# Mask rows copied by VectorE and expert weights requested along the stages, in a vision block with a mixture of experts

**Profile.** One profiled execution on the slowest core, in us unless ns is written; L12 is line 12 of the kernel. 1 busy time (PEld: TensorE's weight loads), 2 busy tenths in 40 slices (PEclk: granted clock), 3 DMA queues, 4 the chain that ended last, 5 costly groups with the idle time before them and its releaser, 6 DMA issues.

```text
span 277.4 us, 8148 instructions
## 1 busy us (share of the span) xinstructions
PE 228.2 (82%) x2880; PEld 202.9 (73%) x2881; DVE 143.5 (52%) x496; ACT 142.2 (51%) x414; POOL 85.4 (31%) x93
## 2 busy tenths in 40 slices
PE   6699899789999899686155999999999999999100
PEld 6688679669987688665153989999999999999100
DVE  3136998656889997567840142423342424241154
ACT  1056676534576587334023666666666666664004
POOL 5000072013175451034730033333333324242423
PEclk9599999959999999686566899999999999999755
DMA  6843299900011899200372023231313131322273
GB/s 172 271 135 128 68 282 239 216 3 2 0 62 67 228 324 247 62 4 0 109 254 61 1 33 57 32 59 30 59 30 59 30 59 30 59 32 28 30 227 113
DMA packets 23928, 27.07 MB, mean 98 GB/s; under 512 B 3577, under 2 KB 19963, under 8 KB 23900
## 3 DMA queue, kind: packets, MB, share of 16 engines
q1 hardware_dynamic: 17638, 21.41, 27.9%
q0 software_dynamic: 4080, 3.97, 9.7%
q10 hardware_dynamic: 2182, 1.31, 1.5%
HBM read 19.00 MB, written 7.68 MB: 96 GB/s over the span
## 4 chain that ended last, share of the span: by engine, by line
PE 69%; DVE 10%; DMA 8%; issue 5%; ACT 3%; POOL 3%; SPq 1%; DVEq 0%; ACTq 0%
PE ps L1027 17%; PE ps L1015 11%; PE ps L1019 7%; PE ps L874 6%; PE ps L904 5%; PE ps L965 4%; PE ps L933 3%; PE ps L879 3%; PE ps L919 3%; DMA sb_xin<-patches 3%; POOL rows_in L428 2%; PE ps L952 2%; PE ps L901 2%; PE ps L943 2%; DMA sb_qk<-rows_in 2%
## 5 line engine op out<-in xcount | busy, mean ns | idle before, releaser
L447 POOL DMA_INDIRECT acc<-sb_xin,sb_tok_g x23 | 36.6, 1591 | 82.3 <-DVE sb_xin L797 82.3
L553 ACT ACTIVATE sb_big<-ps,sb_b1s 128x128 f32<-128x128 f32 x138 | 38.2, 376 | 27.0 <-PE ps L1019 27.0
L1027 PE MATMUL ps<-sb_w2s,sb_big 128*128 x276 | 50.8, 334 | 0.0
L1027 PEld LDWEIGHTS ps<-sb_w2s,sb_big 128*128 128x128 f32 x276 | 44.2, 190 | 2.8
L1015 PE MATMUL ps<-sb_qk,sb_big 128*128 128x128 f32 x276 | 36.0, 282 | 0.4 <-ACT sb_qk L545 0.4
L407 POOL TENSOR_TENSOR sb_rstd<-sb_ve,sb_minus_half 128x2 f32<-128x2 f32 (+1 forms) x16 | 10.4, 651 | 83.1 <-DVE sb_ve L659 83.1
L1015 PEld LDWEIGHTS ps<-sb_qk,sb_big 128*128 128x128 f32 x276 | 33.9, 198 | 0.9 <-issue 0.9
L792 DVE TENSOR_SCALAR sb_tok_g<-sb_qk,sb_cst 128x1 int32 x23 | 4.9, 214 | 52.4 <-PE ps L1027 52.4
L784 DVE COPY sb_big<-sb_w1s 128x1152 f32 x23 | 18.1, 788 | 24.7 <-issue 12.4
L615 DVE TENSOR_SCALAR sb_big<-sb_qk,sb_cst 96x256 f32<-96x256 f32 x64 | 19.6, 365 | 8.3 <-ACT sb_qk L485 8.1
L874 PE MATMUL ps<-sb_wtok,sb_xin 128*128 128x192 f32 x96 | 19.8, 363 | 3.6 <-DMA sb_xin<-patches 3.6
(11 more groups left out here) (137 smaller groups left out, 377.7 us busy)
## 6 DMA issues: line engine op xcount, KB each, us to landing
sb_w2s<-w SPq DMA_DIRECT2D x8, 576.0 KB, 7.0
sb_xin<-patches SPq DMA_DIRECT2D x7, 384.0 KB, 5.8
sb_qk<-rows_in SPq DMA_DIRECT2D x23, 104.0 KB, 1.9
sb_w1s<-w SPq DMA_DIRECT2D x8, 288.0 KB, 5.7
sb_w1s<-w SPq DMA_DIRECT2D x24, 96.0 KB, 5.7
acc<-sb_empty SPq DMA_DIRECT2D x1, 1152.0 KB, 8.4
sb_b2s<-b SPq DMA_DIRECT2D x1, 768.0 KB, 6.9
acc<-sb_xr SPq DMA_DIRECT2D x1, 768.0 KB, 4.0
```

Of the source, the lines that this page charges most:

```text
L447: nc.gpsimd.indirect_dma_start(out=acc, out_offset=bass.IndirectOffsetOnAxis(ap=tok_g[:, b], axis=0), in_=yb[:, b], in_offset=None, comput ...
L553: ins = nc.scalar.activation(hid[:, b, m], up_bank(b, m), ACT.Gelu, bias=b1s[:, bass.ds(e, 1), m:m + 1].rearrange("p o n -> p (o n)"))
L1027: ins = mm(ps[:, 6 + b, 0:D], hid[:, b, m], w2s[:, bass.ds(e, 1), m].rearrange("p o n -> p (o n)"), start=(m == 0), stop=(m == MH - 1))
```

**Old kernel.**

| what | value |
|---|---|
| time, median of three | 276.31 us |
| the profiled execution: its time, its span | 279.28 us, 277.4 us |
| TensorE, VectorE, ScalarE, GpSimd busy | 82%, 52%, 51%, 31% of the span |
| TensorE busy in 16 to 34, 34 to 56, 56 to 90, 90 to 117 us | 16.71, 20.11, 31.98, 23.42 us |
| share of the DMA engines' time in these four stretches | 0.31, 0.94, 0.08, 0.82 |
| both mask transfers: issued; size in the tiles | at 1.73 and 2.02 us; 8 and 48 KB |
| packets of ScalarE's queue in the first 14 us, share of the DMA engines' time | 518, 3.7% (SyncE's queue: 2298, 73.4%) |
| first preparation on VectorE that needs the constants, L596 to L606 | 10.14 to 11.45 us |
| first use of the expert weights (L1015) | 150.47 us |

**Computes.**

```python
h = einsum('bnk,dk->bnd', patches(x), W)              # 64 images of 16 tokens, 192 features
q, k, v = split(einsum('bnhd,hde->bnhe', heads(h), W_qkv) + b_qkv, 3)   # per head, 12 heads of 16
p = softmax(q k^T / sqrt(192))                        # each image attends to itself only
h = _layernorm(h + (p v) @ W_out + b_out)
# then, on h: layernorm, a second attention (qkv_w, proj_w), residual, layernorm, and
top_val, top_idx = top_k(t @ gate_w.T + gate_b, 2)    # 1024 tokens, 8 experts
for e in range(8):
    he = gelu(t @ w1[e].T + b1[e])                    # 192 -> 768
    ye = he @ w2[e].T + b2[e]                         # 768 -> 192
    out = out + cw[:, e:e + 1] * ye
return _layernorm(h + (x2 + out))                     # x2: the residual before the experts
```

**Modification.** The masks are loaded once, as two rows of 160 numbers, into a tile of their own (mrows), and VectorE copies them into qT and kbd, tile by tile, eight copies in all, ahead of its wait for the constants; the scores of tile t wait for the copies of that tile. The list of transfers on SyncE's queue for patches E to H, expert weights, the second bias and the zeros is replaced by a list of 22 entries, each with the stage that it waits for; w1 and w2 of an expert are separate entries, so that experts 0 to 3 are requested from the scores of tile D to the second projection of D, and experts 4 to 7 from the embedding of F to the second attention's scores of G. The zeros of the accumulator come last, and the small block of zeros in rows_in comes first.

```diff
--- before.py
+++ after.py
@@ -147,6 +147,7 @@
         minus_half = sb("minus_half", [P, 2])
         wtok = sb("wtok", [P, KIN, D])
         wheads = sb("wheads", [FC, NC_, 3, HD])
+        mrows = sb("mrows", [FC + 2, P + QT])
         wqkv1 = sb("wqkv1", [FC + 1, NC_, 3, FC])
         wqkv2 = sb("wqkv2", [FC, NC_, 3 * D])
         wout = [sb(f"wout{a}", [FC + 1, NC_, D]) for a in range(2)]
@@ -240,7 +241,7 @@
             return [sem(n) for n in names.split()]
 
 
-        s_const, s_mask_rows, s_ln_gb = sems("s_const s_mask_rows s_ln_gb")
+        s_const, s_mask_rows, s_masked, s_ln_gb = sems("s_const s_mask_rows s_masked s_ln_gb")
         s_wtok, s_wtok_rest, s_wheads, s_wq1, s_wlater, s_wmoe = sems("s_wtok s_wtok_rest s_wheads s_wq1 s_wlater s_wmoe")
         s_x, s_x_rest = [sem(f"s_x{t}") for t in range(TG)], sem("s_x_rest")
 
@@ -308,12 +309,14 @@
             def after(stage, t):
                 sp.wait_ge(S[{"tok": "tok", "s": "score", "proj": "proj"}[stage.rstrip("01")]], nth(stage, t))
 
-            def load_expert(e):
+            def load_w1(e):
                 sp.dma_start(w1s[0:FC, e, 0:HID], w1[:, e, 0]).then_inc(s_wmoe, 16)
                 sp.dma_start(w1s[FC:P, e, 0:HID], w1[0:P - FC, e, 1]).then_inc(s_wmoe, 16)
                 for u in range(2):
                     sp.dma_start(w1s[u * KB:(u + 1) * KB, e, HID:WU].rearrange("p (j n) -> p j n", n=P),
                                  w1[P - FC:FC, e, 1].rearrange("p (j u n) -> p j u n", u=2, n=P)[:, :, u]).then_inc(s_wmoe, 16)
+
+            def load_w2(e):
                 sp.dma_start(w2s[:, e], w2[:, e]).then_inc(s_wmoe, 16)
 
             halves = [slice(k, k + KIN // 2) for k in (0, KIN // 2)]
@@ -335,20 +338,26 @@
                 sp.dma_start(dst[FC:FC + 1, NC_ - 1, :], bias).then_inc(s_wlater, 16)
             sp.dma_start(wqkv2[:], w_qkv2).then_inc(s_wlater, 16)
 
-            for t in range(TG, NT):
-                after("tok", t - TG)
-                load_x(t)
+            def zero_acc():
+                sp.dma_start(acc[T:].rearrange("(r p) d -> p r d", p=P),
+                             empty[:, 0:D].unsqueeze(1).broadcast_to([P, NT + XB, D])).then_inc(s_acc, 16)
+
+            def load_b2():
+                sp.dma_start(b2s[:], b2.partition_broadcast(P)).then_inc(s_wmoe, 16)
+
             sp.wait_ge(s_zero_tile, 1)
             sp.dma_start(rows_in[E * RS:], empty[:]).then_inc(s_zeroed, 16)
-            for e in range(E):
-                after("proj0", e)
-                load_expert(e)
-                if e == 0:
-                    sp.dma_start(b2s[:], b2.partition_broadcast(P)).then_inc(s_wmoe, 16)
-                if e == TG:
-                    sp.dma_start(acc[T:].rearrange("(r p) d -> p r d", p=P),
-                                 empty[:, 0:D].unsqueeze(1).broadcast_to([P, NT + XB, D])).then_inc(s_acc, 16)
-
+            for when, load, n in (("tokD", load_x, 4), ("tokD", load_x, 5), ("s0D", load_w1, 0), ("proj0A", load_x, 6),
+                                  ("proj0B", load_w2, 0), ("proj0D", load_x, 7), ("s1A", load_w1, 1), ("s1B", load_w2, 1),
+                                  ("s1D", load_b2, None), ("s1C", load_w1, 2), ("proj1A", load_w2, 2), ("proj1B", load_w1, 3),
+                                  ("proj1D", load_w2, 3), ("tokF", load_w1, 4), ("tokG", load_w2, 4), ("tokH", load_w1, 5),
+                                  ("s0F", load_w2, 5), ("proj0G", load_w1, 6), ("s1E", load_w2, 6), ("s1F", load_w1, 7),
+                                  ("s1G", load_w2, 7), ("proj1E", zero_acc, None)):
+                after(when[:-1], "ABCDEFGH".index(when[-1]))
+                if n is None:
+                    load()
+                else:
+                    load(n)
 
             def zero_tail(eng, e):
                 first = eng.value_load(tail[0:1, e:e + 1], min_val=0, max_val=E * RS - P)
@@ -459,10 +468,7 @@
         def _(act):
             act.dma_start(wheads[:], w_qkv1).then_inc(s_wheads, 16)
             act.dma_start(wqkv1[FC:FC + 1], b_qkv1).then_inc(s_wq1, 16)
-            act.dma_start(qT[FC:FC + 2].rearrange("p c (t q) -> p (c t) q", q=P),
-                          masks[:, 0:P].unsqueeze(1).broadcast_to([2, NC_ * TG, P])).then_inc(s_mask_rows, 16)
-            act.dma_start(kbd[FC:FC + 2].rearrange("p c h (g k) -> p (c h g) k", k=QT),
-                          masks[:, P:P + QT].unsqueeze(1).broadcast_to([2, NC_ * HC * TG * 4, QT])).then_inc(s_mask_rows, 16)
+            act.dma_start(mrows[FC:FC + 2], masks[:, 0:P + QT]).then_inc(s_mask_rows, 16)
 
             def take_h(t):
                 act.wait_ge(S["tok"], nth("tok", t))
@@ -591,6 +597,13 @@
             nc.vector.memset(run[:], 0.0).then_inc(s_run, 1)
             s0.done(nc.vector.memset(lnT[FC:FC + 1], 1.0))
             s0.done(nc.vector.memset(aT[FC:FC + 1], 1.0))
+            dve.wait_ge(s_mask_rows, 16)
+            for t in range(TG):
+                nc.vector.tensor_copy(qT[FC:FC + 2, :, tokens(t)],
+                                      mrows[FC:FC + 2, 0:P].unsqueeze(1).broadcast_to([2, NC_, P])).then_inc(s_masked, 1)
+                nc.vector.tensor_copy(kbd[FC:FC + 2, :, :, tokens(t)].rearrange("p c h (g k) -> p (c h) g k", k=QT),
+                                      mrows[FC:FC + 2, P:P + QT].unsqueeze(1).unsqueeze(1).broadcast_to([2, NC_ * HC, 4, QT])
+                                      ).then_inc(s_masked, 1)
             dve.wait_ge(s_const, 16)
             s0.join()
             nc.vector.tensor_copy(empty[:, D + E:RW].bitcast(I32), cst[:, C_END - 1:C_END].broadcast_to([P, E])
@@ -924,7 +937,7 @@
             def scores(a, t):
                 by_head = bank(t)[:, 0:H * QT].rearrange("p (j h k) -> p h j k", j=KC, h=HK)
                 if a == 0:
-                    pe.wait_ge(s_mask_rows, 32)
+                    pe.wait_ge(s_masked, 2 * (t % TG + 1))
                 pe.wait_ge(S["q_ev"], nth(f"qk{a}", t))
                 pe.wait_ge(S["kbd"], nth(f"qk{a}", t))
                 for c in range(NC_):
```

**Effect.** The edit saved 3.8% of the run time.

The changed kernel took 267.03 us (median of four, 265.60 to 268.12) beside 277.26 us for the kernel before on the same chip: a ratio of 0.962, 95% interval 0.954 to 0.970. The profiled executions had spans of 277.4 and 266.3 us, 11.1 us apart.

What follows compares the result with a forecast made beforehand. The prediction took TensorE to bound the kernel from 16 to 117 us. From 276.3 us it subtracted 3 us for pauses and 1 us for masks, giving 272.3 us, range 268.8 to 275.8.

Steps and rivals of the forecast that it cites:

- 1 us for the masks: At the start TensorE stands 3.56 us for the first patches; mask transfers sharing the DMA engines may cost 1 to 1.5 us.
- 3 us for the pauses of TensorE: Four pauses near the two busy DMA stretches, 5.36 us together; spreading the weight requests was to return most, 3 us.
- the four places: TensorE's pauses of 1.67, 1.25, 1.69 and 0.75 us, in or just behind stretches with DMA engines 0.94 and 0.82 busy.
- The price on VectorE: Eight mask copies, estimated 6.4 us, mostly fit before the constants, ending near 11 us; preparation ends near 12.5 us.
- the zeroing: Zeros of the accumulator, now requested later, were still to end well before 150 us.
- the quiet stretch: From 56 to 90 us, between the busy DMA stretches; TensorE's longest pause there was taken as 0.41 us.
- its slower case: Mask rows land late, copies push preparation 2 us past the embedding, pauses stay: 278.5 us; slower by over 2% 0.04.

**Why the prediction was wrong: both places were right, both sizes too small.**

The main cause of the 10.2 us has two parts that add up: without the small mask runs the first patches land earlier and TensorE keeps its clock, and with the expert weights requested in pieces along the stages TensorE stops less often for its instructions and runs less at half clock. With the masks alone changed, the start became 5.0 us shorter and the rest stayed as long as before (115.6 us from the first keys to the last indirect stores, 115.4 before). With the list of requests alone changed, the start stayed slow and that stretch became 6.65 us shorter (108.8 us). The full change gained 5.25 and 6.27 us there, and lost 0.4 us behind. Over all traced kernels the stretch took 115.4 to 118.4 us where whole experts were requested at once, and 108.8 to 110.8 us with the list (the kernel with all weights held back aside). The prediction had given 272.3 us: 1 us for the masks and 3 us for the pauses of TensorE.

**The masks were put at 1 us and were worth 5.** The step that failed priced the small transfers by their queue's own share of the DMA engines' time, 3.7% of 14 us, and allowed 1 to 1.5 us for slowing others. That counts what their packets took, and far too little of what they did to others: around 5 us the engines moved 84 to 184 GB/s with the small runs, and 281 to 409 GB/s without them. With the old transfers added to the changed kernel, into memory that nobody waits for, TensorE again stood for patches, 1.04 and 1.65 us, and the first transposition moved from 9.57 to 11.99 us. The Trainium skill's page "DMA: Bandwidth & Descriptors", section "Why small descriptors are slow (HBM only)", puts a fixed overhead on every packet and descriptor. By that rule the small runs themselves are dear, but in this trace their own time is the lesser part: from 4.5 to 6.3 us they used 10.4% of the engines' time, while the large loads beside them went from 0.64 MB at 99.3% down to 0.20 MB at 64.1%. Why the large loads lost so much is not shown.

**The clock was left out of the start.** TensorE stood for 3.56 us, then 18 matmuls took 5.81 us, at a granted clock of 0.50 from 9 to 12 us; with the masks alone changed the stop was 0.45 us, and the same 18 matmuls took 3.61 us at full clock. That divides the gain of the masks alone, 5.02 us at the first transposition: the patches landed 2.81 us earlier (6.37 us instead of 9.18), and the clock gave 2.20 us. With 32 dummy matmuls in the wait of the kernel before, the clock's part came by itself: the patches landed 0.57 us later than before, the 18 matmuls were through in 3.69 us, and the first transposition came 1.55 us earlier. Two executions with the same transfers at the start (the kernel before, and the one with the list alone) lie 0.9 us apart at the first transposition, so the sizes of the parts may scatter by as much.

**The pauses were put at 3 us gained out of 5.36; they gave 2.41 us, but 6.27 came back.** The step that failed counted only the time in which TensorE stood. Behind the pauses it ran at half clock, in all about 13.7 us before and 3.4 us after: a projection's four matmuls took 1.58 us before and 0.85 us after at the same place (the second projection of tile E). The page showed this before the change: the clock's digits are 5 and 6 in those slices. Pauses (2.41 us) and half clock (at most half of 10.3 us, less where TensorE did not set the pace) together can carry the 6.27 us; they were not separated further.

**The reason given for the pauses holds for two of the four places.** The prediction read the pauses as TensorE's instructions arriving late behind a full DMA. That they are late instructions the traces show: in all eight, each of the 20 pauses over 0.6 us in which TensorE waited for nothing visible lies after exactly 1,473, 1,729, 3,521 or 3,777 of TensorE's instructions, multiples of 256 apart, also in a kernel with 64 more instructions ahead, and ends 1.23 to 1.71 us after a 16 KB packet of the instruction queue. The traffic of whole experts makes the pauses at 1,473 and 3,521. Where whole experts were requested, TensorE had already started 1,438 to 1,473 instructions when the fifth packet began, and 3,439 to 3,521 when the thirteenth did; with the list, or with all weights held back, it was 1,203 to 1,219 and 3,331 to 3,375, and no such pause came.

The other two places do not need traffic: with all weights held back, pauses of 1.09 and 1.00 us stayed at 1,729 and 3,777, where only instructions were being moved. At the first of them TensorE, deep in a run of 128 short matmuls, got through its last 188 instructions in 1.23 us, and went on only 2.31 us after the packet just ahead had begun. Traffic lengthens these too (1.64 and 1.31 us with the list). The stretch from the first keys to the second projection of tile E took 93.9 us with all weights held back, 96.1 with the list and 100.8 with whole experts, and without the weights the half clock vanished. Why TensorE goes on only 1.23 to 1.71 us after a packet is not shown. The Trainium skill's page "Runtime: NRT & Kernel Launch", section "Instruction fetch mechanics", says that an engine's instructions are fetched by DMA in blocks of 16 KiB, 256 instructions, and that crossing a block is mostly hidden. Size and count agree with the trace: the instruction queue moved 18 packets and 0.29 MB, 16 KB each, and the pauses lie multiples of 256 instructions apart. Most crossings were hidden here too, but four were not before, and two after.

**The price on VectorE and the zeroing were right.** The eight copies of mask rows by VectorE took about 0.28 and 0.97 us a pair, 5.0 us in all, against the estimated 6.4; they ended at 8.65 us instead of near 11, when the constants were already there, and the preparation that needs the constants ended at 10.00 us, half a microsecond ahead of the first keys at 10.51. The embedding no longer ended at 15 us but at 9.7, so there was less room than was counted on. Moving only the zeros of the accumulator behind the last expert changed nothing (ratio 0.998, 0.993 to 1.003).

Three details of the prediction were wrong without weight in the outcome. The pieces are not all of at most 576 KB, as the second bias is 768 KB and the zeros are 1,152 KB. The 0.41 us that it took for the longest pause of the quiet stretch lies between two operations of ScalarE, and 0.56 us at 88.15 us between two of VectorE; the chain has no pause of TensorE there. And 276.3 us plus the 2 us of its slower case are 278.3 us, not 278.5.

Open stays what the late requests for patches give by themselves, and whether the exact stages of the list matter beyond spreading: neither was tried alone.

**What to carry to other kernels.**

Price many small runs by what the large transfers beside them lose in GB/s, not by their own share of the DMA time, and let a compute engine repeat a small pattern while the first loads come in. A stop of TensorE can cost twice: read the granted clock behind each stop, and where it has fallen, count what the matmuls there lose at half speed as part of what the stop costs. Where TensorE pauses for nothing visible, count its instructions from pause to pause and look for packets of the instruction queue just ahead. Transfers that nobody waits for can still set the time: spread them where their deadline allows it.

**What the runs showed of the hardware.**

Whether a stop lowers the clock depends on more than its length. A pause of 1.64 us was followed by about 3.4 us at half clock in the changed kernel, one of 1.31 us by none, and with the old mask runs put back stops of 1.04 and 1.65 us at the start left the clock at 1.00, where one stop of 3.56 us before had brought it to 0.50. The pauses also vary between kernels whose traffic at that place is requested in the same way: the second burst showed 1.69 and 0.75 us in the kernel before, and 3.25 us in one piece where only the masks had changed. There the packet of instructions began 0.56 us after TensorE had already stopped (105.62 and 105.06 us); before, it began 1.00 us ahead of the stop (109.69 and 110.69 us).
